# The last result loads, additions and stores of a mixture-of-experts kernel, put at other places among its last blocks

## Chip, cores, metric

The kernel runs on one core of one Trainium2 chip. The metric is the device time of one execution in microseconds. The core's engines each run their own list of instructions and wait for each other through semaphores: PE (TensorE, matmul), DVE (VectorE), ACT (ScalarE), POOL (GpSimd) and SP (SyncE, which only issues DMAs here). DMAs are also issued by ACT and POOL.

## What is computed

`x` and `ctx` are 64 x 64 x 128. A cross attention with linear feature maps, a causal self attention with 16 heads, and then a mixture of 8 experts of which each token uses two:

```python
x = x + xattn(layernorm(x), ctx, ctx, mask, ...)
h = layernorm(x)
h = h + attention(layernorm(h, ln1), Wq, bq, Wk, bk, Wv, bv, Wp, bp)
flat = layernorm(h, ln2).reshape(-1, 128)                 # 4096 tokens
top_v, top_i = top_k(flat @ gate_W + gate_b, 2); w = softmax(top_v)
for e in range(8):
    mid = gelu(flat @ exp_W1[e] + exp_b1[e])              # 128 -> 512
    out += w_full[:, e:e+1] * (mid @ exp_W2[e] + exp_b2[e])   # 512 -> 128
x = x + h + out
```

All is float32.

## The kernel before

The 4096 tokens are worked in 8 groups of 512 (4 tiles of 128). A first, long part runs the two attentions for all groups as a software pipeline. For each group it also works out which two experts each token goes to, and POOL scatters the token rows, sorted by expert, to a DRAM buffer `sorted_rows`.

The second part works off 71 blocks (numbered 0 to 70, `BLOCKS` = 71) of 128 sorted rows, each with one expert. Blocks 0 to 40 need only groups 0 to 5 (`FIRST` = 6, `SURE` = 41) and begin while the last two groups are still in attention. For one block:

- SP (`load_block`, L376 to L384) loads the 128 rows (65 KB, `rows`, a ring of 12) and the expert's first weight (256 KB, `w1`, 4 buffers). The weight's load waits for the semaphore `mid_ps` of TensorE four blocks earlier; the next block's rows stand behind it in SP's list.
- PE transposes the rows (`rows_T`, L659, three blocks ahead), multiplies by the first weight (`middle`, L669, one block ahead) and by the second (`output`, L680).
- DVE scales the transposed rows (`turn`, L1921, tile `hT`, three blocks ahead), adds the bias to the result (L1927, tile `plain`) and multiplies it by the token's weight (`weigh`, L1932, tile `back`).
- ACT applies GELU in four pieces of 128 x 128 (L1067, tile `mid`).
- POOL scatters the 128 result rows to `result_rows` in DRAM (L1411, indirect DMA, semaphore `returned`), one row for each pair of token and expert.

Then each group's two result tiles (j = 0, 1, 256 KB each, one for a token's first and one for its second expert) are loaded back, added to `acc`, in which the residual lies, and stored. There are 16 loads and 16 additions, n = 2 g + j for group g, and 8 stores. The results of groups 0 to 5 are complete in DRAM once blocks 0 to 55 have been scattered (`WHOLE` = 55), so their 12 loads stand on ACT from block 60 on (`RESULTS_AT` = 60): two ahead of block 60, one ahead of each later one. DVE's additions n = 0 to 5 stand one behind each of blocks 64 to 69; the other ten stand behind block 70. ACT's eight stores stand behind its last block, each waiting for its group's second addition (`out_ok`). The four loads of groups 6 and 7 stand last on SP, behind a wait for every scatter (L405). The `add_result` helper waits for both loads of its group.

The order on each engine is the order in which the code is written; nothing reorders it.

Of the kernel before, what the change touches and what calls it, by code (L numbers as in the profile page):

```python
# [22 lines left out]
def xattn_attention_moe(nc: bass.Bass, a, out):  # L23
# [6 lines left out]
    GROUPS = TILES // T  # L30
# [8 lines left out]
    FIRST = 6  # L39
    BLOCKS = (2 * TOKENS + E * (P - 1)) // P  # L40
# [3 lines left out]
    RESULTS_AT = WHOLE + 5  # L44
    LAST, PREV = GROUPS - 1, GROUPS - 2
    REGION = TOKENS + P
    SPARE = E * REGION
    RING = 12
# [12 lines left out]
    with ExitStack() as ctx:  # L61
# [6 lines left out]
        def sems(names):  # L68
            return [ctx.enter_context(nc.semaphore(n)) for n in names.split()]
# [156 lines left out]
        first = [places[:, i // 2, 2 * (i % 2) + j, :, :] for i in range(GROUPS) for j in range(2)]  # L226
# [29 lines left out]
        y_loaded = x_loaded + c_loaded + m_loaded  # L256
        row_loaded = sems(" ".join(f"row_loaded{i}" for i in range(RING)))
        returned = sems(" ".join(f"returned{i}" for i in range(RING)))
# [43 lines left out]
        ALL = range(GROUPS)  # L302
# [5 lines left out]
        result_v = result_dram.rearrange("(j g p t) d -> g j p t d", j=2, g=GROUPS, t=T)  # L308
# [3 lines left out]
        def chunk(i):  # L312

            end = PART_BLOCKS[0] if i < PART_BLOCKS[0] else BLOCKS
            return min(i + CHUNK, end) if (i - end + PART_BLOCKS[0 if i < PART_BLOCKS[0] else 1]) % CHUNK == 0 else None

        def table_part(engine, table, i, top):

            return nc.values_load_multi_w_load_instructions(
                table[0:1, i:chunk(i)], engines=[engine], min_val=0, max_val=top,  # L320
                skip_runtime_bounds_check_because="block_table clamps the expert and builds the row from clamped counts")[1]

        with nc.Block() as block:
            @block.sync
            def _(sp):
# [60 lines left out]
                def load_results(g):  # L386
                    for j in range(2):
                        sp.dma_start(first[2 * g + j], result_v[g][j]).then_inc(row_loaded[g], 16)
# [14 lines left out]

                for s in range(RING):
                    sp.wait_ge(returned[s], ((BLOCKS - 1 - s) // RING + 1) * 16)  # L405
                for g in range(FIRST, GROUPS):
                    load_results(g)
                sp.wait_ge(stored, 16 * GROUPS)

            @block.tensor  # L410
            def _(pe):
# [273 lines left out]
                def blocks(low, high):  # L685
                    for i in range(low, high):
                        if i == PART_BLOCKS[0]:
                            pe.wait_ge(table_ok, 2)
                        if chunk(i):
                            held["experts"], held["at"] = table_part(mybir.EngineType.PE, expert_of, i, E - 1), i  # L690
                        if i + 1 < BLOCKS:
                            middle(i + 1)
                        if i + 3 < BLOCKS:
                            rows_T(i + 3)
                        output(i, held["experts"][i - held["at"]])
# [220 lines left out]
            def _(act):  # L916
# [143 lines left out]
                def gelu(i, expert):  # L1060
                    s = i % 2
                    if i >= 2:
                        act.wait_ge(y2_ps, i - 1)
                    for c in range(CH):
                        if c % 2 == 0:
                            act.wait_ge(mid_ps, 2 * i + c // 2 + 1)
                        A(mid[s][:, c, :], hidden[(2 * i + c // 2) % 3][:, c % 2 * P:c % 2 * P + P], ACT.Gelu,  # L1067
                          bias=b1[:, bass.ds(expert, 1), c]).then_inc(mid_ok, 1)

                def blocks(low, high):  # L1070
                    for i in range(low, high):
                        if i == 0:
                            act.wait_ge(table_ok, 1)
                            act.wait_ge(moe_loaded, (2 * E + 2) * 16)
                        if i == PART_BLOCKS[0]:
                            act.wait_ge(table_ok, 2)
                        if chunk(i):
                            held["experts"], held["at"] = table_part(mybir.EngineType.Activation, expert_of, i, E - 1), i
                        gelu(i, held["experts"][i - held["at"]])
# [67 lines left out]
                        copy_xT(b - 1)  # L1147

                def load_results(g, j):
                    act.dma_start(first[2 * g + j], result_v[g][j]).then_inc(y_loaded[g], 16)  # L1150

                def store(g):
                    act.wait_ge(out_ok, g + 1)
                    act.dma_start(out_v[g], acc[:, g, :, :]).then_inc(stored, 16)
# [72 lines left out]
                blocks(19, RESULTS_AT)  # L1227
                for s in range(RING):
                    act.wait_ge(returned[s], ((WHOLE - s) // RING + 1) * 16)
                load_results(0, 0)  # L1230
                for n in range(1, 2 * FIRST):
                    load_results(n // 2, n % 2)
                    if RESULTS_AT + n - 1 < BLOCKS:
                        blocks(RESULTS_AT + n - 1, RESULTS_AT + n)
                for g in ALL:
                    store(g)

            @block.gpsimd
            def _(pool):
# [274 lines left out]
            def _(dve):  # L1514
# [402 lines left out]
                def turn(i):  # L1917
                    dve.wait_ge(rT_ps, i + 1)
                    if i >= 4:
                        dve.wait_ge(mid_ps, 2 * i - 6)  # L1920
                    V.tensor_scalar(hT[i % 4][:, :], turned[i % 2][:, 0:P], cols[:, G2], cols[:, B2],  # L1921
                                    ALU.mult, ALU.add).then_inc(rT_ok, 1)
# [12 lines left out]
                def add_result(g, j):  # L1935
                    if g < FIRST:
                        dve.wait_ge(y_loaded[g], GROUPS // 2 * 16 + 32)
                    else:
                        dve.wait_ge(row_loaded[g], ((BLOCKS - 1 - g) // RING + 1) * 16 + 32)
                    dve.wait_ge(res_ok, g + 1)  # L1940
                    dve.drain()
                    last = V.tensor_tensor(acc[:, g, :, :], acc[:, g, :, :], first[2 * g + j], ALU.add)
                    if j == 1:
                        last.then_inc(out_ok, 1)

                def blocks(low, high):
                    for i in range(low, high):
                        if chunk(i):
                            held["experts"], held["at"] = table_part(mybir.EngineType.DVE, expert_of, i, E - 1), i
                        if i + 3 < BLOCKS:  # L1950
                            turn(i + 3)
                        weigh(i, held["experts"][i - held["at"]])
# [191 lines left out]
                count_passed(BLOCKS - SURE, 2 * E)  # L2144
                blocks(28, 29)
                second_table()
                blocks(29, BLOCKS - 6)
                for n in range(6):
                    add_result(n // 2, n % 2)
                    blocks(BLOCKS - 6 + n, BLOCKS - 5 + n)  # L2150
                for n in range(6, 2 * GROUPS):
                    add_result(n // 2, n % 2)


# [23 lines left out]
```

## Time and profile before

| | |
|---|---|
| three timed runs | 573.75, 577.29, 578.72 us (median 577.29) |
| the profiled execution | 573.3 us, its span 570.8 us |
| busy share of the span | PE 88%, DVE 64%, ACT 53%, POOL 60% |
| GELU pieces, ACT | 284 of 368 ns |
| scatters of results, POOL | 71 of 978 ns |
| additions of results, DVE, 128 x 512 | 16 of 692 ns |
| DMA issues of results | 12 loads from ACT, 4 from SP, 8 stores from ACT, 256 KB each |

The span is what the profiler recorded from the first to the last instruction; the profiled execution's own time lies 2.5 us above it. Times in a view count from the span's start. "Idle before" is how long the engine stood ahead of an instruction, and the arrow names what ended that; "issue" is time for which the profile shows no cause. A row with SPq, ACTq or DVEq is that engine's instruction stream, as when it issues a DMA.

### The profile page before, as it was taken

How to read it: one execution, taken by the hardware profiler on the slowest of the kernel's cores; microseconds unless marked ns; L12 is line 12 of the kernel's file. 1: busy time of each engine (PE TensorE's matmuls, PEld its weight loads, DVE VectorE, ACT ScalarE, POOL GpSimd, SP SyncE). 2: the span in 40 equal slices, each digit the busy share in tenths (PEclk: the TensorE clock that was granted, in tenths of full speed). 3: DMA queues.
4: the chain of work that ended last, by engine and by line, in shares of the span. 5: the costliest groups of instructions: out<-in, count | busy, mean ns of one | idle time of the engine just before them, and what ended most of it. 6: DMA issues, size and time to landing. Idle time of an engine off the chain costs nothing.

```text
span 570.8 us, 14148 instructions
## 1 busy us (share of the span) xinstructions
PE 500.7 (88%) x4446; PEld 410.8 (72%) x4446; DVE 366.1 (64%) x1162; ACT 300.3 (53%) x911; POOL 340.9 (60%) x416
## 2 busy tenths in 40 slices
PE   4987999999999999999999999899977787988890
PEld 3645767767777777777767676599966776988890
DVE  4767677787697697696597584825734453444465
ACT  4227456667467467466566374455734244444540
POOL 4837358358688688688568668415664654344441
PEclk9999899999999999998999998969998889899996
DMA  5940100001001001000000000236645456766876
GB/s 129 168 95 2 38 2 25 16 1 40 20 21 42 17 20 42 17 21 8 13 20 2 20 20 29 53 110 187 180 133 137 147 150 160 200 174 169 273 245 197
DMA packets 57852, 47.70 MB, mean 84 GB/s; under 512 B 15407, under 2 KB 44466, under 8 KB 57781
## 3 DMA queue, kind: packets, MB, share of 16 engines
q1 hardware_dynamic: 46930, 32.85, 22.6%
q0 software_dynamic: 4320, 8.47, 4.3%
q10 hardware_dynamic: 6530, 5.51, 3.2%
q8 instruction: 37, 0.61, 0.4%
q14 instruction: 35, 0.28, 0.2%
HBM read 35.18 MB, written 12.08 MB: 83 GB/s over the span
## 4 chain that ended last, share of the span: by engine, by line
PE 49%; DVE 17%; issue 9%; ACT 7%; SPq 4%; POOL 4%; DMA 4%; DVEq 3%; another core or an unknown queue 2%; ACTq 1%; POOLq 0%
PE bank L669 8%; PE bank L680 7%; PE bank L572 5%; PE bank L599 4%; PE bank L416 4%; ACT places L944 4%; PE bank L494 4%; PE bank L577 2%; DVE places L1688 2%; PE bank L586 2%; DVE mx L1720 2%; PE bank L487 2%; POOL h_rs L1255 1%; DVE places L1606 1%
## 5 line engine op out<-in xcount | busy, mean ns | idle before, releaser
L1067 ACT ACTIVATE mid<-bank,b 128x128 f32<-128x128 f32 x284 | 81.9, 368 | 91.3 <-PE bank L669 59.5
L1411 POOL DMA_INDIRECT result_rows<-back,rows x71 | 69.4, 978 | 92.0 <-DVE back L1932 71.2
L669 PE MATMUL bank<-hT,w 128*128 128x128 f32 x568 | 82.8, 290 | 10.5 <-ACT mid L1067 8.9
L680 PE MATMUL bank<-w,mid 128*128 x568 | 80.9, 286 | 3.2 <-issue 3.2
L669 PEld LDWEIGHTS bank<-hT,w 128*128 128x128 f32 x568 | 74.6, 203 | 12.5 <-ACT mid L1067 8.1
L680 PEld LDWEIGHTS bank<-w,mid 128*128 128x128 f32 x568 | 73.1, 200 | 4.6 <-issue 3.9
L1399 POOL DMA_INDIRECT sorted_rows<-send,slot_u x64 | 64.1, 1001 | 16.3 <-issue 15.4
L1379 POOL TENSOR_TENSOR km<-kb,head 128x512 f32<-128x512 f32 x56 | 58.4, 1049 | 24.2 <-ACT kb L1004 13.3
L599 PEld LDWEIGHTS bank<-vbd,pT 128*128 128x128 f32 x512 | 64.9, 196 | 7.3 <-ACT pT L1029 4.1
L572 PE MATMUL bank<-km,qbd 128*128 128x512 f32 x128 | 67.1, 606 | 0.0
L599 PE MATMUL bank<-vbd,pT 128*128 128x36 f32 x512 | 65.5, 275 | 0.9 <-ACT pT L1029 0.9
L1921 DVE TENSOR_SCALAR hT<-bank,cols 128x128 f32<-128x128 f32 x71 | 28.9, 408 | 50.3 <-PE bank L659 31.3
L1720 DVE TENSOR_REDUCE mx<-bank 128x8 fp32r<-128x512 f32 x64 | 43.3, 685 | 16.0 <-PE bank L572 12.7
L1029 ACT COPY pT<-bank 128x512 f32<-128x512 f32 x64 | 37.7, 588 | 21.8 <-PE bank L599 14.5
L1023 ACT ACTIVATE pr<-bank 128x512 f32<-128x512 f32 x64 | 38.7, 607 | 17.8 <-PE bank L577 17.0
L1927 DVE TENSOR_TENSOR plain<-bank,b 128x128 f32<-128x128 f32 x71 | 20.5, 289 | 41.6 <-PE bank L680 18.1
L944 ACT ACTIVATE places<-bank 128x128 f32<-128x128 f32 x128 | 34.3, 299 | 16.0 <-PE bank L530 9.7
L586 PE MATMUL bank<-ident,pr 128*128 128x128 f32 x256 | 39.9, 279 | 0.0
L586 PEld LDWEIGHTS bank<-ident,pr 128*128 128x128 f32 x256 | 30.6, 146 | 11.4 <-issue 7.9
L577 PE MATMUL bank<-mx,neg_ident 128*128 128x512 f32 x64 | 33.8, 531 | 3.3 <-DVE mx L1720 3.3
L416 PEld LDWEIGHTS bank<-wx,places 128*128 128x128 f32 x192 | 26.0, 208 | 9.3 <-ACT places L925 3.5
L416 PE MATMUL bank<-wx,places 128*128 128x128 f32 x192 | 28.9, 299 | 3.7 <-DVE wx L1547 1.6
(213 smaller groups left out, 984.7 us busy)
## 6 DMA issues: line engine op xcount, KB each, us to landing
w<-in_L_ffn_exp_W_dram SPq DMA_DIRECT2D x79, 256.0 KB, 4.0
rows<-sorted_rows SPq DMA_DIRECT2D x71, 65.0 KB
places<-result_rows ACTq DMA_DIRECT2D x12, 256.0 KB
places<-in_x_dram SPq DMA_DIRECT2D x8, 256.0 KB
places<-in_ctx_dram SPq DMA_DIRECT2D x8, 256.0 KB
out_dram<-acc ACTq DMA_DIRECT2D x8, 256.0 KB
result_rows<-back,rows POOLq DMA_INDIRECT x71
sorted_rows<-send,slot_u POOLq DMA_INDIRECT x64
```

What stands on the lines that cost most here:

```text
L416: last = pe.matmul(t4(psum[:, :])[:, t, :], lhsT[:, t * P:t * P + P], rhs, start=True, stop=True)
L572: pe.matmul(bank_n[:, :], qbd[u][:, n % 2, n // 2, :], km[n % 2][:, :, :], start=False, stop=True).then_inc(s_ps, 1)
L586: last = pe.transpose(probT_bank[:, j * P:j * P + P], pr[:, n % 2, j * P:j * P + P], ident[:, :])
L599: last = pe.matmul(pv_bank[:, hp * W:hp * W + W].rearrange("p (b c) -> p b c", b=BPT), pT[:, j, :], vbd[u][:, t, :, hp, :], start=True, st ...
L669: last = pe.matmul(hidden[pair % 3][:, c % 2 * P:c % 2 * P + P], w1[s % 4][:, c * P:c * P + P], hT[s % 4][:, :], start=True, stop=True)
L680: last = pe.matmul(result[s % 2][:, 0:D], mid[s % 2][:, c, :], w2[:, bass.ds(expert, 1), c, :].rearrange("p o d -> p (o d)"), start=c == 0 ...
L944: last = A(t4(squares)[:, t, :], t4(psum[:, :])[:, t, :], ACT.Square, scale=D ** -0.5, accum_out=sums[:, at + t:at + t + 1])
L1067: A(mid[s][:, c, :], hidden[(2 * i + c // 2) % 3][:, c % 2 * P:c % 2 * P + P], ACT.Gelu, bias=b1[:, bass.ds(expert, 1), c]).then_inc(mid_o ...
L1379: G.tensor_tensor(km[n % 2][:, :, :], kb[u][:, n % 2, t * S:t * S + S].unsqueeze(1).broadcast_to([P, HG, S]), head8[:, :].unsqueeze(2).bro ...
L1399: G.indirect_dma_start(out=sorted_dram, out_offset=bass.IndirectOffsetOnAxis(ap=slot_u[u][:, j, t:t + 1], axis=0), in_=send[u][:, t, j, :] ...
L1411: G.indirect_dma_start(out=result_dram, out_offset=bass.IndirectOffsetOnAxis(ap=rows[s][:, D:D + 1].bitcast(U32), axis=0), in_=back[i % BA ...
L1720: V.tensor_reduce(mx[:, n % 2, :], score_bank[n % 2][:, :].rearrange("p (h k) -> p h k", h=HG), AX.X, ALU.max).then_inc(mx_ok, 1)
```

## The change

Three helpers give the places. `loads_at(i)` lists the loads n (0 to 11) that stand ahead of block i on ACT: 0 and 1 at block 60, 2 at 61, 3 and 4 at 62, 5 at 63, and so on to 11 at 67. `adds_at(i)` is the same list three blocks later: DVE's additions 0 and 1 stand behind block 63, 2 behind 64, and so on to 9 and 10 behind 69 and 11 behind 70. A group's store stands on ACT ahead of a block, three blocks after the second of its additions: store 0 ahead of block 66, 1 ahead of 68, 2 ahead of 69, 3 ahead of 70, and 4 and 5 behind the last block. The loads of group 6 stay on SP; those of group 7 go to ACT, behind store 5 and a wait for every scatter, and stores 6 and 7 behind them.

```diff
+        def loads_at(i):
+            return [n for n in range(2 * FIRST) if n * 2 // 3 == i - RESULTS_AT]
+        def adds_at(i):
+            return loads_at(i - 3)
+        def adds_to(end):
+            return [n for i in range(end) for n in adds_at(i)]
...
                 for s in range(RING):
                     sp.wait_ge(returned[s], ((BLOCKS - 1 - s) // RING + 1) * 16)
-                for g in range(FIRST, GROUPS):
-                    load_results(g)
+                load_results(PREV)
                 sp.wait_ge(stored, 16 * GROUPS)
...
                 def load_results(g, j):
-                    act.dma_start(first[2 * g + j], result_v[g][j]).then_inc(y_loaded[g], 16)
+                    act.dma_start(first[2 * g + j], result_v[g][j]).then_inc(
+                        y_loaded[g] if g < FIRST else row_loaded[g], 16)
...
-                load_results(0, 0)
-                for n in range(1, 2 * FIRST):
-                    load_results(n // 2, n % 2)
-                    if RESULTS_AT + n - 1 < BLOCKS:
-                        blocks(RESULTS_AT + n - 1, RESULTS_AT + n)
-                for g in ALL:
-                    store(g)
+                for i in range(RESULTS_AT, BLOCKS):
+                    for n in loads_at(i):
+                        load_results(n // 2, n % 2)
+                    for n in adds_at(i - 3):
+                        if n % 2:
+                            store(n // 2)
+                    blocks(i, i + 1)
+                for g in range(FIRST):
+                    if 2 * g + 1 not in adds_to(BLOCKS - 3):
+                        store(g)
+                act.wait_ge(out_ok, FIRST)
+                for s in range(RING):
+                    act.wait_ge(returned[s], ((BLOCKS - 1 - s) // RING + 1) * 16)
+                load_results(LAST, 0)
+                load_results(LAST, 1)
+                store(PREV)
+                store(LAST)
...
-                blocks(29, BLOCKS - 6)
-                for n in range(6):
-                    add_result(n // 2, n % 2)
-                    blocks(BLOCKS - 6 + n, BLOCKS - 5 + n)
-                for n in range(6, 2 * GROUPS):
+                blocks(29, RESULTS_AT)
+                for i in range(RESULTS_AT, BLOCKS):
+                    blocks(i, i + 1)
+                    for n in adds_at(i):
+                        add_result(n // 2, n % 2)
+                for n in range(len(adds_to(BLOCKS)), 2 * GROUPS):
                     add_result(n // 2, n % 2)
```

DVE's list at the end of the program, blocks 68 to 70, before (`acc<-acc,places` is an addition, `plain` and `back` are the block's two steps):

```order
L1927 TENSOR_TENSOR plain0<-bank1,b2 128x128
L1932 TENSOR_SCALAR back4<-plain0,rows8 128x128
L1942 TENSOR_TENSOR acc<-acc,places 128x512
L1927 ISA
L1927 TENSOR_TENSOR plain1<-bank3,b2 128x128
L1932 TENSOR_SCALAR back5<-plain1,rows9 128x128
L1942 TENSOR_TENSOR acc<-acc,places 128x512
L1927 ISA
L1927 TENSOR_TENSOR plain0<-bank1,b2 128x128
L1932 TENSOR_SCALAR back6<-plain0,rows10 128x128
L1942 TENSOR_TENSOR acc<-acc,places 128x512 x10
```

And the same place of the changed kernel, whose lines are numbered 22 higher:

```order
L1949 TENSOR_TENSOR plain0<-bank1,b2 128x128
L1954 TENSOR_SCALAR back4<-plain0,rows8 128x128
L1964 TENSOR_TENSOR acc<-acc,places 128x512
L1949 ISA
L1949 TENSOR_TENSOR plain1<-bank3,b2 128x128
L1954 TENSOR_SCALAR back5<-plain1,rows9 128x128
L1964 TENSOR_TENSOR acc<-acc,places 128x512 x2
L1949 ISA
L1949 TENSOR_TENSOR plain0<-bank1,b2 128x128
L1954 TENSOR_SCALAR back6<-plain0,rows10 128x128
L1964 TENSOR_TENSOR acc<-acc,places 128x512 x5
```

Two additions instead of one stand ahead of the last block's `plain`, and five instead of ten behind its `back`.

ACT's list at its end, from the middle of block 70 on, before (`out_0_dram<-acc` is a store):

```order
L1067 ACTIVATE mid0<-bank2,b1 128x128
L1067 ISA
L1067 ACTIVATE mid0<-bank5,b1 128x128
L1067 ISA
L1067 ACTIVATE mid0<-bank5,b1 128x128
L1154 DMA out_0_dram<-acc 128x4x128 x8
```

And in the changed kernel (11 and 12 lines higher), with what each instruction waits for, from the store ahead of block 70 on:

```order
L1166 DMA out_0_dram<-acc 128x4x128 [waits out_ok]
L1078 ISA [waits mid_ps,y2_ps]
L1078 ACTIVATE mid0<-bank2,b1 128x128
...
L1078 ACTIVATE mid0<-bank5,b1 128x128
L1166 DMA out_0_dram<-acc 128x4x128 [waits out_ok] x2
L1161 DMA places<-result_rows 128x512 [waits returned6,returned5,returned7,returned4,returned8,returned3,returned9,returned2,returned10,returned1,returned11,returned0,out_ok]
L1161 DMA places<-result_rows 128x512
L1166 DMA out_0_dram<-acc 128x4x128 [waits out_ok] x2
```

A store stands ahead of the block's GELU pieces, and two loads stand between the stores of groups 4 and 5 and those of groups 6 and 7.

## Rows read from the trace of the kernel before

**Rows 1.** The page: the span, and the chain that ended last, by engine.
```profile
span 570.8 us, 14148 instructions
PE 49%; DVE 17%; issue 9%; ACT 7%; SPq 4%; POOL 4%; DMA 4%; DVEq 3%; another core or an unknown queue 2%; ACTq 1%; POOLq 0%
```
**Rows 2.** The chain of waits from 556 on: start us, us, what.
```profile
555.86 0.30 DVE back L1932
...
558.23 2.12 DMA result_rows<-back,rows
...
560.49 0.33 SPq L388
...
561.34 0.45 SPq L388
...
561.84 4.58 DMA places<-result_rows
```
**Rows 3.** Timeline, TensorE: start us, us, engine line op, count [idle before <-releaser].
```profile
542.28 0.14 PEld L659 LDWEIGHTS bank<-ident,rows 128*128 128x128 f32 x1 [1.25 <-DMA rows<-sorted_rows]
...
553.98 1.95 PE L680 MATMUL bank<-w,mid 128*128 x16
```
**Rows 4.** Timeline, DVE, from an addition behind block 65 to block 70's `plain`.
```profile
549.08 0.69 DVE L1942 TENSOR_TENSOR acc<-acc,places 128x512 f32<-128x512 f32 x1
549.69 0.40 DVE L1921 TENSOR_SCALAR hT<-bank,cols 128x128 f32<-128x128 f32 x1
...
555.54 0.29 DVE L1927 TENSOR_TENSOR plain<-bank,b 128x128 f32<-128x128 f32 x1 [0.75 <-PE bank L680]
...
556.24 0.69 DVE L1942 TENSOR_TENSOR acc<-acc,places 128x512 f32<-128x512 f32 x1
556.85 0.28 DVE L1927 TENSOR_TENSOR plain<-bank,b 128x128 f32<-128x128 f32 x1
557.17 0.29 DVE L1932 TENSOR_SCALAR back<-plain,rows 128x128 f32<-128x128 f32 x1
```
**Rows 5.** Groups by line, DVE, 544.4 to 557.5: count | busy, mean ns | idle before.
```profile
L1942 DVE TENSOR_TENSOR acc<-acc,places 128x512 f32<-128x512 f32 x6 | 4.2, 692 | 0.6
L1932 DVE TENSOR_SCALAR back<-plain,rows 128x128 f32<-128x128 f32 x7 | 2.3, 335 | 0.2
L1927 DVE TENSOR_TENSOR plain<-bank,b 128x128 f32<-128x128 f32 x7 | 2.0, 285 | 1.4 <-PE bank L680 0.7 <-issue 0.6
L1921 DVE TENSOR_SCALAR hT<-bank,cols 128x128 f32<-128x128 f32 x4 | 1.6, 407 | 1.3 <-issue 1.0 <-PE bank L659 0.3
```
**Rows 6.** Timeline, DVE, the tail.
```profile
557.55 4.56 DVE L1942 TENSOR_TENSOR acc<-acc,places 128x512 f32<-128x512 f32 x6
565.07 3.01 DVE L1942 TENSOR_TENSOR acc<-acc,places 128x512 f32<-128x512 f32 x4 [2.95 <-DMA places<-result_rows]
```
**Rows 7.** Timeline, ACT: one block's load issue, and block 70.
```profile
536.44 0.88 ACT L1067 ACTIVATE mid<-bank,b 128x128 f32<-128x128 f32 x3 [0.76 <-issue]
536.99 0.33 ACTq L1150 DMA_DIRECT2D places<-result_rows  x1
...
553.88 0.88 ACT L1067 ACTIVATE mid<-bank,b 128x128 f32<-128x128 f32 x3 [0.65 <-PE bank L680]
```
**Rows 8.** Stretches: us, busy by engine, PEclk, DMA share, GB/s.
```profile
531.00:546.00 15.00, 13.55 (x116) 12.89 (x115) 6.62 (x20) 7.73 (x28) 6.66 (x7) 1.00 0.90 297
546.00:556.00 10.00, 9.93 (x89) 9.74 (x88) 7.60 (x19) 5.81 (x20) 4.98 (x6) 1.00 0.77 224
...
561.00:563.00 2.00, 0.00 (x0) 0.00 (x0) 1.04 (x2) 0.00 (x0) 0.00 (x0) 0.50 0.65 140
```
**Rows 9.** Timeline, SP: a rows load issued behind a weight load.
```profile
537.37 0.37 SPq L380 DMA_DIRECT2D rows<-sorted_rows  x1
```
**Rows 10.** DMA queues in 563 to 564: packets, MB, share of 16 engines' time.
```profile
q10 hardware_dynamic: 475, 0.24, 78.4%
q1 hardware_dynamic: 78, 0.14, 35.3%
```

## Prediction

> **What bounds the kernel now.** I read the page first, then the chain of waits over the last 15 us, then the timeline of each engine over the last 40 us, and last the transfers. The change touches only what runs from block 60 on, so everything before that is taken as unchanged. The page says the kernel as a whole is TensorE's: half of the chain that ended last is PE [rows 1]. The reader should not take that average into the tail. The chain of waits after 555.86 has no matmul in it: DVE's `back` of block 69 is followed by Pool's scatters, the last of them (block 70) at 558.23; its write lands 2.12 us later, SP issues four result loads one behind the other from 560.49 on, the last, issued at 561.84, lands 4.58 us later, at 566.42 [rows 2]; the last additions end at 568.08 [rows 6], and the last store ends the span at 570.8 [rows 1]. TensorE's last matmuls are issued at 553.98 and take 1.95 us [rows 3], so from 555.9 on it is out of the path.
>
> Blocks are told apart by counting `plain` on DVE backwards: 556.85 is block 70, 555.54 is 69 [rows 4]. DVE's timeline of blocks 64 to 70 is the second thing to see: with one addition in each block it is nearly full. Its last `plain` starts at 556.85, just when the addition begun at 556.24 is through (0.69 us long), although TensorE was done with block 70 at 555.93 [rows 3, 4]. So DVE, not TensorE, already sets when the last block leaves. The grouped view of 544.4 to 557.5 gives what room it has: of its idle time 0.7 + 0.6 us stood before `plain` and 0.3 us before `hT` with something else late, and the 1.0 us "issue" before `hT` is where DVE loads its next part of the expert table (at block 65), which stays [rows 5].
>
> Third, the 6 additions of groups 3 to 5 that follow the last block run from 557.55 to 562.11, and the next addition waits until 565.07 for its load [rows 6]. They lie wholly beside the scatter, the issue and the flight of the last loads.
>
> **The change, part by part.** (1) *Six additions leave the tail.* Worth nothing: DVE waits 2.95 us more behind the last of them [rows 6].
>
> (2) *Five of them now stand ahead of the last `back`.* Before, six additions precede it (n = 0 to 5); now eleven (n = 0 to 10), in a 2-1-2-1 pattern behind blocks 63 to 69, with two between `plain` of 69 and `plain` of 70. One addition is 692 ns [rows 5]. In a row six take 4.56 us, 0.76 each; between `back` and a `hT` it moves what follows by 0.61 (549.08 to 549.69) [rows 4, 6]. I take 0.72: 5 x 0.72 = 3.6 us more. What it can swallow is DVE's idle time that waited for TensorE, 1.6 us [rows 5]. Net 3.6 - 1.6 = **+2.0 us** on the end of the last `back`, 557.46 [rows 4] becoming about 559.5. Bounds: 5 x 0.61 less all idle time of the four rows but the table load (0.6 + 0.2 + 1.4 + 1.3 - 1.0 = 2.5) is +0.55; 5 x 0.76 with nothing swallowed is +3.8. The `hT` of blocks 67 to 70 come later too; they are made three blocks ahead, so 1 to 2 us of lateness is covered by the prefetch, and would show as a PE wait on `hT` if the cover fails.
>
> (3) *Loads 1.5 to a block instead of 1, from 531.7.* ACT pays 0.33 us of issue for each [rows 7]; ACT has 0.7 us idle in a block there, so a double issue fits. The transfers are another matter. In 531 to 546 the 16 DMA engines were busy 0.90 of the time at 297 GB/s, in 546 to 556 0.77 at 224 [rows 8]: four loads move from the second stretch into the first. Already before, TensorE stood 1.25 us for `rows` there: the `rows` DMA issued at 537.37, behind a 256 KB weight load in SP's list, was used only at 542.28 [rows 3, 9]. One extra load lies ahead of it: 0.26 MB at the 0.38 MB a us that both queues together moved with the engines full [rows 10] is 0.7 us if all of it lands in front of the late rows, nothing if the queues leave it for later. I take **+0.4**, bounds 0 and +1.5 (two extra loads in front).
>
> (4) *Stores 0 to 3 on ACT ahead of blocks 66, 68, 69, 70.* Each waits for an addition, and the four GELU pieces of the block are queued behind it; TensorE's `output` waits for those. With DVE as in (2) the addition n = 7 ends near 555.3, so GELU of block 70 starts near 555.8 rather than 553.88 [rows 7], takes the same 1.15, and `output` of 70 ends near 557.3, 1.5 us before DVE wants it. Cost 0; without that cover every us beyond 1.5 counts in full. Their transfers leave a stretch that had room for them, worth nothing but for one: store 5 moved most of its 0.24 MB in 563 to 564, where ACT's queue q10 had 78% of the engines' time and the loads' q1 35% [rows 10]. That is about -0.8 us on the last loads. Stores 6 and 7 stay last; from the last addition to the end stays 2.7 us.
>
> (5) *The last four loads on two queues.* SP's four issues began from 560.49 to 561.84, 0.45 apart [rows 2]; with two on each queue the last begins 0.9 earlier. But in 561 to 563 the engines moved only 140 GB/s although three of the four had been issued by 561.4 [rows 2, 8], so I take -0.4 (bounds 0, -0.9). All four then land about 6.1 (566.42 - 560.35) - 0.8 - 0.4 = 4.9 us after the scatter did. Against that: on one queue group 6 was complete at 565.07, 1.35 before the last load, and four additions of 3.01 us started then [rows 6]. On two queues both groups' loads share the engines, so I expect no group to be early: additions end 4.9 + 3.0 = 7.9 us after the scatter's landing, before 568.08 - 560.35 = 7.73. Net **+0.2**, bounds -1.2 (SP's pair lands first as before) and +0.5.
>
> The row [rows 10] shows one queue's transfer slowing the other's. The Trainium skill ("DMA: Bandwidth & Descriptors", section "Issuing engines are not separate DMA queues") says the same: issuing from several engines only saves the issuing time. By it the saving would be the full 0.9 of issue, and the sum 0.5 lower than mine.
>
> **Sum.** +2.0 + 0.4 + 0.2 = **+2.6 us**. The profiled execution took 573.3 (span 570.8 and 2.5 around it), so 575.9 for such a one. The profiled run is below all three timed ones (573.75, 577.29, 578.72); the mean of the four is 575.8, and a new median may fall anywhere among them. I put the forecast on that mean: 575.8 + 2.6 = **578.4 us**, +0.45%.
>
> **The rivals.** *A: the additions fit, and the tail gains.* If DVE's idle time takes up nearly all of it (the lower bound +0.55), the extra loads stay out of the way of `rows`, and SP's pair lands first (-1.2), the sum is -0.65; if stores 4 and 5 also leave the loads a clear field, at best -2. For it speaks the 3.0 us wait for the loads in the tail. Against it speaks that the last `plain` already waits for an addition. Time: 573.8 to 575.2.
>
> *B: the transfers collide, and it is slower by over 1%.* Place: blocks 60 to 67, where the DMA share is already 0.90. If `rows` and weights are late by the whole of what is put ahead of them, four loads and the first two stores, that is 6 x 0.7 = 4.2 us more PE stall instead of my 0.4, and the sum is +6.4: 582.2. It decides for "slower" once `rows` and weights are late by over 3.6 us more than now. For it: a PE wait of 1.25 us on `rows` there already. Against it: only 1 or 2 of those loads are ahead of the late `rows`, and in 546 to 556 the engines had a quarter of their time free.
>
> *C: ACT's stores hold the last GELUs.* If n = 7 is late by over 1.5 us more than reckoned, block 70 waits for it, then two more additions, then goes out: +1 to +2 on top, 579.4 to 580.4. The 1.5 us of cover speaks against it.
>
> *D: nothing visible.* The change does what it says, but all terms cancel within +-0.5: 575.3 to 576.3.
>
> **How the numbers follow.** Forecast (DVE queue longer, +1 to +4.5) 0.53; A 0.15; B 0.13; C 0.09; D 0.10. "Within 1%" is about what a measurement of this kernel can tell from no change, here 5.8 us. The medians themselves wander by 2 to 3 us. So the forecast, A, C and D are nearly all within 1%; four fifths of B and about one in sixteen of the rest fall beyond it on the slow side: slower 0.16. Faster needs -5.8 us, more than A's best; only scatter of the runs gives it: 0.05. Within 1%: 0.79. Range 574.0 to 583.5: below, A's middle; above, B with the unknowns at their upper bounds. About 1 in 10 is left out on either side.
>
> **What would show each step.** Right: last `back` on DVE ends about 2 us later relative to the blocks before, DVE with almost no idle time from block 63 on, the additions' group idle under 1 us there; the last scatter starts 0.77 us after that `back`, as now; the four last loads are issued within 0.9 us, and the first of the last four additions starts only about 5 us after the scatter's landing, with no second wait among them. Step 3 is wrong if PE's waits on `rows` or weights between 531 and 546 grow by more than 1 us or not at all. Step 4 is wrong if PE `output` of block 70 waits for GELU and DVE waits for `output`. The whole is wrong if the last scatter starts no later than before: then only the tail's saving is left, and the kernel is faster by 1 to 2 us.

## The result, and the profile after

| | before | changed |
|---|---|---|
| median of 15 runs each | 573.75 us | 577.55 us |
| mean of the same 15 | 573.83 us | 577.85 us |
| ratio | | 1.0091, 95% interval 1.0061 to 1.0122 |
| profiled execution, span | 570.8 us | 575.7 us |

The change makes the kernel 0.9% slower, about 5 us by this ratio and 4.0 by the means of all runs. I had forecast +0.45%, and the "before" that the changed kernel was timed against, with more runs, has its median at 573.75 and not at 577.29. The ratio, like all ratios below, leaves out slow runs, those over 1.5% above the fastest of their kernel (three of the 15 before, none of the changed kernel), and as the profiled executions of two experiments below, "loads and additions" and "one queue", were slow ones too, their times up to block 63 are left out of the means further down.

The chain of waits of the changed kernel, from block 68's `back` on (start us, us, what), answers to [rows 2]:

```profile
557.74 0.30 DVE back L1954
...
560.11 0.97 POOL result_rows L1433
...
562.21 2.60 DMA result_rows<-back,rows
...
564.94 0.33 SPq L400
...
565.32 4.46 DMA places<-result_rows
...
572.19 0.69 DVE acc L1964
```

The last scatter starts at 562.21, 0.78 us behind the end of block 70's `back` at 561.43; before it was 0.77.

And DVE's timeline of the same kernel, blocks 64, 65, and 69 on, answers to [rows 4, 6]:

```profile
547.55 0.69 DVE L1964 TENSOR_TENSOR acc<-acc,places 128x512 f32<-128x512 f32 x1
550.47 0.41 DVE L1943 TENSOR_SCALAR hT<-bank,cols 128x128 f32<-128x128 f32 x1 [2.23 <-issue]
...
559.05 0.29 DVE L1954 TENSOR_SCALAR back<-plain,rows 128x128 f32<-128x128 f32 x1
559.43 1.48 DVE L1964 TENSOR_TENSOR acc<-acc,places 128x512 f32<-128x512 f32 x2
560.83 0.28 DVE L1949 TENSOR_TENSOR plain<-bank,b 128x128 f32<-128x128 f32 x1
561.15 0.28 DVE L1954 TENSOR_SCALAR back<-plain,rows 128x128 f32<-128x128 f32 x1
561.52 0.69 DVE L1964 TENSOR_TENSOR acc<-acc,places 128x512 f32<-128x512 f32 x1
...
569.88 3.01 DVE L1964 TENSOR_TENSOR acc<-acc,places 128x512 f32<-128x512 f32 x4 [7.66 <-DMA places<-result_rows]
```

The reader is to see three things: the two additions (1.48 us) between the last two blocks; 2.23 us of "issue" at block 65 where [rows 5] had 1.0; and an end in which all four last additions begin together, 5.07 us after the last scatter landed at 564.81.

DVE's groups in 545 to 561.5 (count | busy us, mean ns | idle before) show which engine sets the pace there: `plain`, the step that takes TensorE's result, never waited, where before it stood 1.4 us [rows 5].

```profile
L1949 DVE TENSOR_TENSOR plain<-bank,b 128x128 f32<-128x128 f32 x7 | 2.0, 281 | 0.0
L1943 DVE TENSOR_SCALAR hT<-bank,cols 128x128 f32<-128x128 f32 x4 | 1.6, 406 | 2.2 <-issue 2.2
```

TensorE waited for DVE instead, twice for a late `hT`:

```profile
550.94 1.16 PE L680 MATMUL bank<-hT,w 128*128 128x128 f32 x8 [0.95 <-DVE hT L1943]
...
553.70 1.16 PE L680 MATMUL bank<-hT,w 128*128 128x128 f32 x8 [0.60 <-DVE hT L1943]
```

Single executions of this kernel differ by several us before block 60 is reached, where both kernels run the same list. So I cut the time from ACT's first result load (ahead of block 60) to the end of the span at marks that each timeline has: the end of `back` of blocks 63 and 70, the landing of the last scatter (where SP's wait ends) and the end of the last addition. In us:

| stage | before | changed | difference |
|---|---|---|---|
| first result load to `back` 63 | 12.67 | 14.48 | +1.8 |
| `back` 63 to `back` 70 | 13.07 | 16.37 | +3.3 |
| `back` 70 to last scatter's landing | 2.89 | 3.38 | +0.5 |
| landing to end of last addition | 7.73 | 8.07 | +0.3 |
| last addition to end of span | 2.72 | 2.81 | +0.1 |
| sum | 39.1 | 45.1 | +6.0 |

The spans differ by 4.9 only because the changed kernel's execution came to block 60 1.1 us sooner (530.58 against 531.72), for no reason in the change. The ratio of many runs says 5.2.

### The profile page after: what moved, and what is told of

It reads as the page before. It is cut to its first block, busy times and chain, and to the rows that moved or that the text cites. A ratio compares the mean times of both kernels' runs of the same rounds, so it can differ in the third digit from the quotient of the medians.

```text
span 575.7 us, 14154 instructions
## 1 busy us (share of the span) xinstructions
PE 501.7 (87%) x4446; PEld 409.6 (71%) x4446; DVE 365.3 (63%) x1162; ACT 300.4 (52%) x911; POOL 341.8 (59%) x416
## 4 chain that ended last, share of the span: by engine, by line
PE 49%; DVE 16%; issue 8%; ACT 7%; SPq 5%; DVEq 4%; POOL 4%; DMA 4%; another core or an unknown queue 2%; ACTq 1%; POOLq 0%
PE bank L680 8%; PE bank L691 6%; PE bank L583 5%; PE bank L610 4%; PE bank L505 4%; PE bank L427 4%; ACT places L955 4%; PE bank L588 2%; PE bank L597 2%; DVE places L1710 2%; SPq L331 2%; DMA rows<-sorted_rows 2%; PE bank L498 2%; DVE mx L1742 1%
## 5 line engine op out<-in xcount | busy, mean ns | idle before, releaser
L680 PEld LDWEIGHTS bank<-hT,w 128*128 128x128 f32 x568 | 73.4, 200 | 15.9 <-ACT mid L1078 8.2
L1040 ACT COPY pT<-bank 128x512 f32<-128x512 f32 x64 | 37.7, 589 | 23.3 <-PE bank L610 13.9
```

The lines of the kernel that those rows point to most:

```text
L680: last = pe.matmul(hidden[pair % 3][:, c % 2 * P:c % 2 * P + P], w1[s % 4][:, c * P:c * P + P], hT[s % 4][:, :], start=True, stop=True)
```

## Experiments

The marks of all of them, in us, stand at the end of the section. Timed ratios are to the kernel before on the same chip.

**Loads alone.** Kernel before with:

```diff
-                load_results(0, 0)
-                for n in range(1, 2 * FIRST):
-                    load_results(n // 2, n % 2)
-                    if RESULTS_AT + n - 1 < BLOCKS:
-                        blocks(RESULTS_AT + n - 1, RESULTS_AT + n)
+                for i in range(RESULTS_AT, BLOCKS):
+                    for n in range(2 * FIRST):
+                        if n * 2 // 3 == i - RESULTS_AT:
+                            load_results(n // 2, n % 2)
+                    blocks(i, i + 1)
```

> The kernel before with only ACT's twelve result loads moved to the changed kernel's places (two, one, two, one ahead of blocks 60 to 67); additions, stores and the last four loads as before. Theory (three parts add up: earlier loads delay the rows of blocks 63 to 66, additions fill DVE, the tail does not gain): about +1.5 us, ratio 1.003, and TensorE waits for `rows` by 1.5 to 2.5 us more in all between block 60 and block 66 than before's 1.8. Rival 1 (only the additions cost, the longer wait for `rows` in the changed kernel was chance): within 0.3 us of the kernel before, waits on `rows` as before. Rival 2 (the loss is in the tail): nothing here either.

Ratio 1.0004 (0.9965 to 1.0043), the trace like before's: TensorE stood 1.87 us for `rows` in one piece, where before stood 0.57 and 1.25. `back` 63 to 70 is 12.98. By itself this run speaks for rival 1, and against the theory's +1.5 us.

**A larger dose: three loads ahead of each of blocks 60 to 63.** As above with `n // 3` for `n * 2 // 3`.

> The kernel before with ACT's twelve result loads three at a time ahead of blocks 60 to 63, the rest unchanged: a larger dose of what e1_loads_only did. Up to `back` of block 63 the changed kernel, e1, e2 and e3 run the same code, and take 14.5, 12.6, 15.2 and 15.7 us from the first result load to there, before and e4 12.7 and 13.0. Theory (result loads put ahead of `rows` and weights delay them): 16 us or more to that mark, TensorE's wait for `rows` or the weights over 3.5 us, ratio 1.005 or more. Rival (the differences up to there are the wander of single executions): 12.6 to 14 us, ratio 1.000.

Ratio 1.0074 (1.0040 to 1.0108). The theory holds: 16.24 us to `back` 63, and nothing else changed (63 to 70: 13.07). TensorE's timeline of this run shows what it is made of (start us, us, count [idle before]):

```profile
542.38 1.06 PE L669 MATMUL bank<-hT,w 128*128 128x128 f32 x8
547.14 0.33 PE L659 MATMUL bank<-ident,rows 128*128 128x128 f32 x1 [3.70 <-DMA rows<-sorted_rows]
547.34 1.84 PE L680 MATMUL bank<-w,mid 128*128 x8
548.98 1.92 PE L669 MATMUL bank<-hT,w 128*128 128x128 f32 x8
```

After the wait the eight matmuls take 1.84 and 1.92 us, not 1.06: the clock has fallen to its lower level. The changed kernel has the same, smaller:

```profile
536.39 1.06 PE L680 MATMUL bank<-hT,w 128*128 128x128 f32 x8
539.42 0.33 PE L670 MATMUL bank<-ident,rows 128*128 128x128 f32 x1 [1.97 <-DMA rows<-sorted_rows]
539.62 1.42 PE L691 MATMUL bank<-w,mid 128*128 x8
540.84 1.91 PE L680 MATMUL bank<-hT,w 128*128 128x128 f32 x8
542.55 0.42 PE L670 MATMUL bank<-ident,rows 128*128 128x128 f32 x1
542.76 1.54 PE L691 MATMUL bank<-w,mid 128*128 x8
544.14 1.06 PE L680 MATMUL bank<-hT,w 128*128 128x128 f32 x8
```

The three groups at 539.62, 540.84 and 542.76 cost 0.36 + 0.85 + 0.48 = 1.7 us over 1.06 each. The mean granted clock of the stretch says it too: 1.00 in 531 to 546 before [rows 8], 0.89 in the same stretch of the changed kernel (1.0 is 2.4 GHz; the lower level is 1.2):

```profile
531.00:546.00 15.00, 13.03 (x101) 12.78 (x101) 6.29 (x19) 6.75 (x24) 5.58 (x7) 0.89 0.97 304
```

**Loads and additions.** Loads as in the first experiment, additions as in the change, stores behind the last block and four loads on SP as before.

```diff
-                blocks(29, BLOCKS - 6)
-                for n in range(6):
-                    add_result(n // 2, n % 2)
-                    blocks(BLOCKS - 6 + n, BLOCKS - 5 + n)
-                for n in range(6, 2 * GROUPS):
+                blocks(29, RESULTS_AT)
+                for i in range(RESULTS_AT, BLOCKS):
+                    blocks(i, i + 1)
+                    for n in range(2 * FIRST):
+                        if n * 2 // 3 == i - 3 - RESULTS_AT:
+                            add_result(n // 2, n % 2)
+                for n in range(2 * FIRST, 2 * GROUPS):
                     add_result(n // 2, n % 2)
```

> The loads as in e1_loads_only, and DVE's additions at the changed kernel's places (eleven of them ahead of the last `back` instead of six); all stores behind the last block and the last four loads on SP, as before. Theory: +4.5 us, ratio 1.008, that is 3 us more than e1_loads_only; from the end of `back` of block 63 to that of block 70 about 15.2 to 16.4 us (before 13.1, changed kernel 16.4). Rival 1: +3 us, all of it between those two marks. Rival 2: under +1 us in time, since the six additions behind the last block go from the tail.

Ratio 1.0047 (1.0004 to 1.0089), less than the 1.008 of the theory. `back` 63 to 70 takes 14.99 us, just under its 15.2, at a granted clock of 1.00, and 1.9 to 2.0 over two kernels with before's additions (13.07, 12.98). That is the price of five more additions ahead of the last `back`. One execution says it to within 0.9 us only: five kernels with before's list between these marks took 12.98 to 13.86 (table below). The changed kernel has 1.4 us more than that, so something else sits there.

**The last four loads on one queue.** The changed kernel, its loads of group 7 put back to SP.

```diff
                 load_results(PREV)
+                load_results(LAST)
...
-                act.wait_ge(out_ok, FIRST)
-                for s in range(RING):
-                    act.wait_ge(returned[s], ((BLOCKS - 1 - s) // RING + 1) * 16)
-                load_results(LAST, 0)
-                load_results(LAST, 1)
                 store(PREV)
```

> The changed kernel with its last four loads back on SP alone. Theory (two queues make both groups complete together and so start the last additions late): 0.3 us faster than the changed kernel, ratio to before 1.008; the first of the last four additions starts about 4.4 us after the last scatter landed, with a gap of under 1 us before the third. Rival (two queues save issue time, 0.45 us for each issue): 0.5 to 0.9 us slower than the changed kernel, ratio 1.010.

Ratio 1.0063 (1.0021 to 1.0104), against the changed kernel's 1.0091; the intervals overlap. The trace is clearer. DVE's and SP's timelines of this run:

```profile
572.01 1.75 SPq L400 DMA_DIRECT2D places<-result_rows  x4
575.47 1.46 DVE L1960 TENSOR_TENSOR acc<-acc,places 128x512 f32<-128x512 f32 x2 [6.18 <-DMA places<-result_rows]
577.56 1.46 DVE L1960 TENSOR_TENSOR acc<-acc,places 128x512 f32<-128x512 f32 x2 [0.63 <-DMA places<-result_rows]
```

The scatter landed at 571.86 (569.28 + 2.58 in its chain of waits), the first addition starts 3.6 us later, and the last ends 7.2 us later instead of 8.1. The four loads as a whole come 0.6 us later than on two queues (group 7 at 5.7 against 5.1), but group 6 comes 1.5 us sooner, and four additions of 3.01 us hang on group 6. My expected gap of under 1 us (0.63) held; the first addition had been expected 4.4 us after the landing, not 3.6.

**Two queues alone.** The kernel before with group 7's loads on ACT, behind the stores of groups 0 to 5 and ahead of those of 6 and 7.

> The kernel before with only the last four loads on two queues: group 6 on SP, group 7 on ACT behind the stores of groups 0 to 5. Theory: +0.2 us, ratio 1.000; all four additions start together, 5 us after the last scatter landed (before 4.7), last four end 8.0 us after it (before 7.7). Rival (issue time saved): -0.9 us, ratio 0.9985, additions end 6.8 us after the landing.

Ratio 1.0015 (0.9975 to 1.0055). The last addition ends 8.1 us after the landing as the theory said, but the first starts 4.6 after it and not 5, and not for the theory's reason:

```profile
563.92 0.81 SPq L388 DMA_DIRECT2D places<-result_rows  x2
566.42 0.84 ACTq L1149 DMA_DIRECT2D places<-result_rows  x2
568.34 1.46 DVE L1948 TENSOR_TENSOR acc<-acc,places 128x512 f32<-128x512 f32 x2 [2.81 <-DMA places<-result_rows]
...
570.40 1.46 DVE L1948 TENSOR_TENSOR acc<-acc,places 128x512 f32<-128x512 f32 x2 [0.61 <-DMA places<-result_rows]
```

ACT issues 2.5 us after SP, since store 5 with its wait for the twelfth addition stands ahead of its loads. The run is no clean test of two queues.

**Each group split over the queues, in the kernel before.** SP takes each group's first load, ACT each group's second.

> The kernel before with the last four loads on two queues, but each group's two loads split over the queues (first on SP, second on ACT) instead of a group to a queue. Theory (a group on each queue makes both groups complete together; in queue order the split one has group 6 complete first): the first of the last four additions starts 4.0 to 4.4 us after the last scatter landed, before group 7 is complete, additions end 7.0 to 7.3 us after it (before 7.7, e4_two_queues 8.1), ratio 0.999. Rival (the queues do not matter, the engines serve what comes in any order): as e4_two_queues, 8.1 us.

Both theories missed. Ratio 1.0062 (1.0031 to 1.0093), additions end 9.1 us after the landing. ACT again issued 2.5 us late (565.91 against 563.41), and now group 6 needs ACT's queue. The same edit in the changed kernel, where both queues issue at once, came after:

> The changed kernel with the last four loads still on two queues, but each group's two loads on different queues. In e4_two_queues and e5_split_halves ACT issued its loads 2.5 us after SP, since store 5 with its wait for an addition stood ahead of them; in the changed kernel both queues issue at once, so here the split is tried alone. Theory (each queue serves its loads in order, both share the engines): group 6 complete after half the bytes, first addition 3.6 to 4.1 us after the last scatter landed (changed kernel 5.07, e3_one_queue 3.6), the last ends 6.6 to 7.1 us after it (8.1 and 7.2). Rival (with two queues nothing is complete before all is): 5.0 and 8.0 us again.

Here the theory holds:

```profile
565.15 0.81 SPq L419 DMA_DIRECT2D places<-result_rows  x2
565.18 0.83 ACTq L1162 DMA_DIRECT2D places<-result_rows  x2
568.97 3.01 DVE L1965 TENSOR_TENSOR acc<-acc,places 128x512 f32<-128x512 f32 x4 [6.53 <-DMA places<-result_rows]
```

The first addition starts 4.0 us after the landing (565.00), the last ends 7.0 after it: 1.1 us better than the changed kernel by swapping which load stands on which queue. Against one queue (7.2) that is 0.2. Ratio 1.0025 (0.9974 to 1.0075), its interval overlapping the changed kernel's.

**Store 0 one block later.** The changed kernel with:

```diff
-                        if n % 2:
+                        if n % 2 and n > 1:
                             store(n // 2)
+                    if i == RESULTS_AT + 7:
+                        store(0)
```

> The changed kernel with only store 0 moved one block later on ACT, ahead of block 67 instead of 66. In the changed kernel and in e3_one_queue DVE's load of its part of the expert table (at block 65) takes 2.78 and 2.70 us, in the kernel before, e1_loads_only, e2_loads_adds and e4_two_queues 1.41 to 1.52; only in the first two has a store been issued just before it (0.9 us). Theory S (the store in flight lengthens the table load): the table load takes 1.4 to 1.6 us here, `back` of 64 to `back` of 65 falls from 3.9 to 2.6 to 2.7 us, the last `back` and the end come 1.2 us earlier, ratio to before 1.007. Rival (the two additions ahead of it, or the longer queue of DVE, lengthen it): stays at 2.7 us, no change in time.

The load of the expert table on DVE (duration min/median/max in ns, first and last start), of the kernel before, of the changed kernel, then of this one:

```profile
L319 DVEq TENSOR_LOAD <-expert_of x1: 1524/1524/1524, 546.4 to 546.4; - x1
```

```profile
L331 DVEq TENSOR_LOAD <-expert_of x1: 2777/2777/2777, 547.6 to 547.6; - x1
```

```profile
L331 DVEq TENSOR_LOAD <-expert_of x1: 1402/1402/1402, 548.5 to 548.5; - x1
```

The changed kernel issues store 0 at 546.64, 1 us ahead of the table load, this one at 549.04, half a microsecond behind its start. `back` 64 to `back` 65 goes from 3.95 to 2.58 us, 63 to 70 from 16.37 to 15.01. Store 0 in flight ahead of the table load is what costs 1.4 us. All five traces of this kernel and its variants show it: with that store ahead of it the table load took 2.78, 2.70, 2.40 and 3.10 us (changed kernel, one queue, three additions behind, after split), and 1.40 here. But the 1.2 us did not show in the time: ratio 1.0104 (1.0062 to 1.0146, few runs), span 575.5 against 575.7. The execution was 1.36 us faster between these marks, but came to block 60 0.8 us later, and its last loads took 0.3 longer. That part of my expectation stays unproven.

**Three additions behind block 70.** The changed kernel with additions 9 to 11 behind the last block.

> The changed kernel with additions 9, 10 and 11 all behind block 70, so that none stands between blocks 69 and 70. Theory (DVE's list sets when the last block leaves): the last `back` comes 1.4 us earlier relative to that of block 63, about 15.0 us instead of 16.4, and the end 1.4 us earlier, less up to 0.5 us if stores 4 and 5 now run into the loads; ratio 1.007. Rival (the last block is held by TensorE or by ACT's GELU behind store 3): the last `back` moves by less than 0.5 us. The last scatter lands 2.12 us after its start where six additions follow it and 2.59 where one does; here three follow, and it starts close behind the one before: 2.1 if that spacing counts.

`back` 63 to 70 is 15.22, 1.15 less; 0.4 of it is the shorter table load. `back` 69 to 70 falls only from 2.09 to 1.31. The rest is held elsewhere:

```profile
558.49 0.38 ACTq L1166 DMA_DIRECT2D out_dram<-acc  x1
558.69 0.29 DVE L1954 TENSOR_SCALAR back<-plain,rows 128x128 f32<-128x128 f32 x1
559.06 1.14 ACT L1078 ACTIVATE mid<-bank,b 128x128 f32<-128x128 f32 x4 [1.40 <-issue]
559.07 0.69 DVE L1964 TENSOR_TENSOR acc<-acc,places 128x512 f32<-128x512 f32 x1
...
559.67 1.15 PE L691 MATMUL bank<-w,mid 128*128 x8 [0.88 <-ACT mid L1078]
...
560.97 0.29 DVE L1949 TENSOR_TENSOR plain<-bank,b 128x128 f32<-128x128 f32 x1 [0.69 <-issue]
```

Store 3, waiting for an addition, held ACT; GELU of block 70 came late, TensorE waited 0.88 us for it and DVE 0.69 for TensorE. With the additions gone the stores' waits are the next thing. Timed 1.0121 (1.0063 to 1.0178, few runs): no gain seen. The landing took 2.60, so spacing of the scatters is not what makes it 2.12.

**All additions behind block 70**, in the kernel before.

> The kernel before with all sixteen additions behind block 70. Theory (DVE's additions cost where they have no idle time to fall into): from `back` of 63 to `back` of 70 12.3 to 12.6 us (before 13.07), set by TensorE now; twelve additions of 0.76 then hold stores 0 to 5 and end about 9.2 us after the last `back`, so stores 3 to 5 run among the last loads: the last addition ends 8.0 to 9.0 us after the last scatter landed (before 7.7), the end +0.3 us. Rival (additions among the blocks are hidden wholly): 13.07 stays. Where the last scatter lands 2.12 us after its start the kernels had six additions behind it, with one or three it was 2.6: here 2.1 if that is so.

`back` 63 to 70 is 12.62, 0.45 less than before and 0.36 under the lowest of the five kernels with before's list: the six additions of before cost little there. The sixteen additions then run without a gap:

```profile
556.30 12.31 DVE L1942 TENSOR_TENSOR acc<-acc,places 128x512 f32<-128x512 f32 x16
557.51 1.09 POOL L1411 DMA_INDIRECT result_rows<-back,rows  x1 [0.30 <-issue]
```

They end 8.3 us after the landing. The last scatter starts 1.3 us behind block 70's `back` (556.21) and not 0.77, since POOL's scatter of block 69 (556.24, 0.97 us long) stands ahead of it, so the gain on DVE does not reach the end. Ratio 1.0003 (0.9960 to 1.0046). The guess on the landing fell: 2.84 us.

**Additions from block 62 on**, one a block, in the kernel before: `blocks(29, RESULTS_AT + 3)`, then eight additions one behind each block, eight behind the last.

> The kernel before with its one addition a block begun behind block 62 instead of 64, so that eight (not six) stand ahead of the last `back` and four behind; loads and stores as before. Theory (one addition a block fits beside TensorE's 1.8 to 1.9 us; store 5 leaves 1.5 us earlier and is off the way of the last loads): 63 to 70 13.0 to 13.5 us, first of the last four additions 3.6 to 4.2 us after the last scatter landed instead of 4.7, from first result load to end 1 us less than before's 39.1. Ratio 0.998. Rival (more additions ahead of the last `back` cost 0.7 us each as in the changed kernel): 63 to 70 14.4 us, no gain.

63 to 70 takes 13.25, within the 12.98 to 13.86 of before's list, so additions at one a block are nearly free; the rival falls. But the first of the last four additions starts 4.5 us after the landing, not 3.6 to 4.2, and the stages sum to 39.2, before's 39.1. Ratio 0.9983 (0.9942 to 1.0024): not to be told from before.

**The same with each group split over two queues.**

> e11_adds_from_62 with the last four loads on two queues, each group split over them, ACT's behind store 5. Theory: store 5 waits for an addition that ends about when the last scatter lands, so ACT issues its loads 0.5 to 1 us after SP; saves issue time of SP (0.9) and loses that again: within 0.5 us of e11_adds_from_62. Rival (two queues never pay here): over 0.5 us slower than e11_adds_from_62.

ACT issued 0.93 us after SP (567.39, 566.46), as expected, but the last addition ends 8.3 us after the landing (566.3), 0.8 later than without the split: the rival. Ratio 0.9988 (0.9954 to 1.0022).

| kernel | load to 63 | wait for `rows` | 63 to 70 | landing to first / end of last addition |
|---|---|---|---|---|
| before | 12.67 | 1.82 | 13.07 | 4.7 / 7.7 |
| two queues | 13.03 | 2.10 | 13.86 | 4.6 / 8.1 |
| split halves | 12.97 | 2.23 | 13.08 | 6.1 / 9.1 |
| adds behind | 12.73 | 1.53 | 12.62 | - / 8.3 |
| adds from 62 | 12.67 | 1.97 | 13.25 | 4.5 / 7.5 |
| the same, split | 14.42 | 2.03 | 13.51 | 5.3 / 8.3 |
| loads only (1.5 a block) | 12.57 | 1.87 | 12.98 | 4.9 / 7.9 |
| loads and additions | 15.19 | 2.87 | 14.99 | 3.6 / 6.6 |
| one queue | 15.71 | 3.38 | 16.28 | 3.6 / 7.2 |
| changed | 14.48 | 2.16 | 16.37 | 5.1 / 8.1 |
| store 0 later | 14.55 | 2.27 | 15.01 | 5.4 / 8.4 |
| three adds behind | 14.65 | 2.61 | 15.22 | 5.6 / 8.6 |
| after split | 13.03 | 2.17 | 16.68 | 4.0 / 7.0 |
| burst (3 a block) | 16.24 | 3.89 | 13.07 | 4.6 / 7.8 |

## Why the prediction was right, and where it was short

The direction, the bound and the mechanism held: slower, within 1%, because DVE's list between blocks 63 and 70 sets when the last block leaves. The size was short, +2.6 of the 5.2 us that the ratio says (4.0 by the means of all runs). With the mean of (3) below for the first stage the stages add up to 0.8 + 3.3 + 0.5 + 0.3 + 0.1 = 5.0.

- (1) *Additions leave the tail at no gain*: right. Behind block 70 one is left of the six, and DVE then waits 7.66 us for its load where it waited 2.95.
- (2) *Five additions ahead of the last `back`, +2.0*: right, 1.9 measured without early stores. "Adds behind" and "adds from 62" show the other doses: none costs 0.45 us less than six, and eight at one a block 0.2 more, both about the scatter of single executions. Whether it is the number, eleven, or the two in one block that overfills DVE was not tried apart: eleven do not fit into these blocks one at a time.
- (2) also held that a late `hT` is covered by the prefetch. That failed: TensorE stood 0.95 and 0.60 us for it, and 0.45 in "loads and additions". It cost no more time, since DVE's `plain` never waited for TensorE. Nor was DVE almost without idle time, as (2) would have shown itself: 2.2 us of it stood at the table load and 1.3 before the additions.
- (2) also took the expert table's load as one that "stays" at 1.0 us of idle time. This is the step that failed: with store 0 just issued it grew to 2.2 (the load itself from 1.5 to 2.8), +1.4. I had costed the stores' waits on ACT, and their transfers only against the last loads, not against the small load of the table.
- (3) *Loads 1.5 to a block, +0.4*: mis-sized. Change against before is +1.8 up to `back` 63, but single executions scatter as much; over the six kernels with one load a block the mean is 13.1, over five with 1.5 a block 13.9, so +0.8, and the burst +3.2. The two sets overlap (12.67 to 14.42 against 12.57 to 14.65), and "loads alone" timed 1.0004, so at 1.5 a block a cost is likely and not shown; at three a block it is (1.0074). The wait for `rows` itself grew about as I reckoned, from 1.95 to 2.2 on the mean. What I left out is that TensorE may come out of such a stand at the lower clock. The mean granted clock of the 13 us from the first load was 0.87 or 0.88 in three of the five and 0.93 in the burst, and 1.00 in five of the six with one load a block; what decides it stays open.
- (4) *Stores on ACT cost 0*: right for the GELUs, with 0.95 us of cover instead of 1.5: `output` of block 70 started at 558.73, after waiting 0.88 us for GELU, and was through at 559.88; DVE's `plain` came at 560.83. The experiment with three additions behind shows the cover gone.
- (4, 5) *The tail, +0.2*: close, +0.3. With the loads on one queue the first addition starts 4.7 us after the landing before, 4.5 in "adds from 62" and 3.6 in "loads and additions"; the addition for which store 5 waits ended 1.8 us after the landing, 0.1 after it and 2.6 ahead of it. That fits the argument that store 5 was in the loads' way; no run moved store 5 alone, and [rows 10] by itself shows only that both queues held the engines at once. A group to a queue takes 1.5 us of the gain away, as the two runs "one queue" and "changed" show. The Trainium skill ("DMA: Bandwidth & Descriptors", section "Issuing engines are not separate DMA queues") holds that a second issuing engine saves only issue time. The trace agrees: all four loads were there 0.6 us sooner than on one queue (5.1 against 5.7), no more than the 0.9 us of issue.
- The landing of the last scatter took 2.6 instead of 2.1 us, +0.5, in no step of the prediction. It was 2.1 to 2.3 in the kernels with one addition a block, 2.6 in those with two in every second block, 2.84 with none. The cause is open.
- The scale: the forecast time of 578.4 lay 0.9 over the measured 577.55, but it stood on a base of 575.8, and with 15 runs the base is 573.75. Part of its nearness is luck.

## What to carry to other kernels

Before moving work under other work, fill in the list of the engine that gets it for every block: one 0.7 us addition in each 1.8 us block was nearly free here, eleven with two in every second block cost 2 us. A small load whose result an engine waits for on the spot can suffer from a bulk store issued a microsecond before it (1.4 us here); look for these first. When transfers move to two queues, put each consumer's parts on both, and let nothing with a wait stand ahead of them: in the changed kernel the additions ended 7.0 us after the last write with the parts split, 8.1 with a group to a queue and 7.2 on one queue, and in the kernel before, where a wait stood ahead, the split ended at 9.1 against 7.7 on one queue. So the second queue won 0.2 us at best.

## What the runs showed of the hardware that I had not expected

- A table load on DVE's stream takes 1.4 to 1.5 us, and 2.4 to 3.1 with a 256 KB store issued from ACT 0.8 to 1.0 us before it. Two 256 KB result loads, issued from ACT at 546.84 and 547.21 in "store 0 later", left the table load at 548.5 at 1.40.
- After a stand of TensorE of 2.16 us three groups of eight matmuls took 1.42, 1.91 and 1.54 us instead of 1.06 (mean granted clock 0.88 over the 13 us from the first load); in "split halves" a stand of 2.23 us left the clock at 1.00, in "the same, split" one of 2.03 did not (0.87).
- With 1 MB of loads issued on two queues from 564.9 on, the engines moved 13 GB/s up to 566, 90 in the next microsecond and 365 in the one after it, in the changed kernel. On one queue, in "one queue" with the issues from 572.0 on, it was 17 GB/s up to 573.1 and 238 in the next microsecond.

```profile
564.90:566.00 1.10, 0.00 (x0) 0.00 (x0) 0.00 (x0) 0.00 (x0) 0.00 (x0) 0.50 0.20 13
566.00:567.00 1.00, 0.00 (x0) 0.00 (x0) 0.00 (x0) 0.00 (x0) 0.00 (x0) 0.50 0.73 90
567.00:568.00 1.00, 0.00 (x0) 0.00 (x0) 0.00 (x0) 0.00 (x0) 0.00 (x0) 0.50 0.97 365
```
